# A state scan whose entering product is made by two engines in turn

### What does this kernel compute?

```python
def _selective_scan(u, dt, A, B, C, D, reverse=False):
    dA = jnp.einsum('bld,dn->bldn', dt, A)
    dB_u = jnp.einsum('bld,bld,bln->bldn', dt, u, B)
    ...
    dA_shift = jnp.pad(dA[:, 1:], ((0, 0), (0, 1), (0, 0), (0, 0)))
    dA_cum = jnp.exp(jnp.flip(jnp.cumsum(jnp.flip(dA_shift, 1), 1), 1))
    xs = jnp.cumsum(dB_u * dA_cum, 1) / (dA_cum + 1e-12)
    y = jnp.einsum('bldn,bln->bld', xs, C)
    ...
    return y + u * D
```

### What does the change do?

For the even states all stays with VectorE, with B spread by TensorE. For the odd states GpSimd makes w, from rows of B that were stored to DRAM from `xdbl` and are loaded again spread over the partitions (two transfers of 8 rows, 1 MB each, beside the four of C). w gets 4 buffers in place of 2, and the matmuls that spread B halve in number. GpSimd issues the product of state g + 3 ahead of the product with C of the even state g.

```diff
--- before.py
+++ after.py
@@ -1216,6 +1216,10 @@
         PIECES = 2
         C_sems = Sems(nc, stack, "L1_attn_C")
         C_in = [C_sems(f"in{piece}") for piece in range(2 * PIECES)]
+
+        B_odd = sb("B_odd", [P, D_STATE, T])
+        B_rows = nc.dram_tensor("L1_attn_B_rows", (2, D_STATE, T), F32, kind="Internal").ap()
+        B_in = [C_sems(f"B_in{d}") for d in range(2)]
         half_guard = sb("half_guard", [P, 1])
         centre_out_proj, _ = weight_centring(K, stack, "L1_attn", DC)
 
@@ -1354,17 +1358,21 @@
                 sem = Sems(nc, inner, "L1_attn_dt")
                 own, act_own, soft_done, dt_ready = sem("dve_own"), sem("act_own"), sem("soft_done"), sem("dt_ready")
                 A_exp, product_done, projected = sem("A_exp"), sem("product_done"), sem("projected")
-                halved, stored = sem("halved"), sem("stored")
+                halved, stored, B_stored = sem("halved"), sem("stored"), sem("B_stored")
                 block = inner.enter_context(nc.Block())
 
                 @block.sync
                 def _(sp):
+                    for d in range(2):
+                        sp.dma_start(B_rows[d], xdbl[d][0:D_STATE]).then_inc(B_stored, 16)
                     for d in range(2):
                         sp.wait_ge(halved, d + 1)
                         sp.dma_start(C_rows[d], half_rows[d][D_STATE:]).then_inc(stored, 16)
                     n = D_STATE // PIECES
                     for d in range(2):
-
+                        sp.wait_ge(B_stored, 32)
+                        sp.dma_start(B_odd[:, d * n:(d + 1) * n], B_rows[d, 1::2].unsqueeze(0).to_broadcast([P, n, T])
+                                     ).then_inc(B_in[d], 16)
                         sp.wait_ge(stored, 32)
                         for piece in range(PIECES):
                             at = slice(piece * n, (piece + 1) * n)
@@ -1441,14 +1449,14 @@
                                              start=(side == 0 and c == 0), stop=False, skip_group_check=True)
         with ExitStack() as loops:
             r, z, state = (sb(n, [P, 4, DC, T], loops) for n in ("r", "z", "state"))
-            w = sb("w", [P, 2, DC, T], loops)
-            scan_states(K, A, dt, after_dt, udt, rows, select, half_guard, C, C_in, r, w, state, z, gate)
+            w = sb("w", [P, 2, 2, DC, T], loops)
+            scan_states(K, A, dt, after_dt, udt, rows, select, half_guard, B_odd, B_in, C, C_in, r, w, state, z, gate)
         norm_of_centred(K, "L1_attn_norm", K.bank[0], [
             (W("out_proj")[:, c * P:(c + 1) * P], gate[:, c]) for c in range(DC)],
             on_pool=lambda pool: clear_head_buffers(K, pool, Sems(nc, stack, "L1_attn_heads")("cleared")))
 
 
-def scan_states(K, A, dt, after_dt, udt, rows, select, half_guard, C, C_in, r, w, state, z, gate):
+def scan_states(K, A, dt, after_dt, udt, rows, select, half_guard, B_odd, B_in, C, C_in, r, w, state, z, gate):
 
 
     nc = K.nc
@@ -1458,7 +1466,9 @@
     a_bank, y_bank = K.bank[0:2] + K.bank[7:8], K.bank[6]
     NA = len(a_bank)
 
-    B_bank = [K.bank[2 + g // 2 % 2][:, g % 2 * T:(g % 2 + 1) * T] for g in range(G)]
+
+    B_bank = {g: K.bank[2 + g // 4 % 2][:, g // 2 % 2 * T:(g // 2 % 2 + 1) * T] for g in range(0, G, 2)}
+    entering = lambda g: w[:, g % 2, g // 2 % 2]
     by_chunk = lambda bank: bank[:].rearrange("p (c s) -> p c s", c=DC)
     wide = lambda ap: ap.unsqueeze(1).to_broadcast([P, DC, T])
     per_piece = G // len(C_in)
@@ -1466,7 +1476,8 @@
     with ExitStack() as stack:
         sem = Sems(nc, stack, "L1_attn_scan")
         B_done, a_done = sem("B_done"), sem("a_done")
-        w_done, state_done, z_done, tanh_done = sem("w_done"), sem("state_done"), sem("z_done"), sem("tanh_done")
+        even_entered, odd_entered = sem("entered_by_dve"), sem("entered_by_pool")
+        state_done, z_done, tanh_done = sem("state_done"), sem("z_done"), sem("tanh_done")
         weighted, summed = sem("weighted"), sem("summed")
         block = stack.enter_context(nc.Block())
 
@@ -1475,8 +1486,8 @@
             def spread_B(pair):
                 if pair >= 2:
 
-                    pe.wait_ge(w_done, 2 * (pair - 1))
-                for g in (2 * pair, 2 * pair + 1):
+                    pe.wait_ge(even_entered, 2 * (pair - 1))
+                for g in (4 * pair, 4 * pair + 2):
                     d, n = steps[g]
                     last = nc.tensor.matmul(B_bank[g], select[:, n, :], rows[d][:], start=True, stop=True)
                 last.then_inc(B_done, 1)
@@ -1488,8 +1499,8 @@
 
             spread_B(0)
             for g in range(G + 3):
-                if g % 2 == 0 and g + 2 < G:
-                    spread_B(g // 2 + 1)
+                if g % 4 == 0 and g + 4 < G:
+                    spread_B(g // 4 + 1)
                 if g >= 3:
                     add(g - 3)
             centre_tokens(K, a_bank[0])
@@ -1531,10 +1542,10 @@
         def _(dve):
             def enter(g):
                 d, n = steps[g]
-                dve.wait_ge(B_done, g // 2 + 1)
-                if g >= 2:
-                    dve.wait_ge(state_done, g - 1)
-                nc.vector.tensor_tensor(w[:, g % 2], wide(B_bank[g]), udt[d][:], ALU.mult).then_inc(w_done, 1)
+                dve.wait_ge(B_done, g // 4 + 1)
+                if g >= 4:
+                    dve.wait_ge(state_done, g - 3)
+                nc.vector.tensor_tensor(entering(g), wide(B_bank[g]), udt[d][:], ALU.mult).then_inc(even_entered, 1)
 
             def guard(g):
                 dve.wait_ge(tanh_done, g + 1)
@@ -1548,13 +1559,13 @@
             for g, (d, n) in enumerate(steps):
                 step = -1 if d else 1
                 flat = lambda ap: ap.rearrange("p c s -> p (c s)")[:, ::step]
-                dve.wait_ge(w_done, g + 1)
+                dve.wait_ge(odd_entered if g % 2 else even_entered, g // 2 + 1)
                 dve.wait_ge(a_done, g + 1)
                 if g >= NS:
                     dve.wait_ge(z_done, g - NS + 1)
-                nc.vector.tensor_tensor_scan(flat(state[:, g % NS]), a_bank[g % NA][:, ::step], flat(w[:, g % 2]),
+                nc.vector.tensor_tensor_scan(flat(state[:, g % NS]), a_bank[g % NA][:, ::step], flat(entering(g)),
                                              0.0, ALU.mult, ALU.add).then_inc(state_done, 1)
-                if g + 1 < G:
+                if g % 2 == 1 and g + 1 < G:
                     enter(g + 1)
                 if g >= 1:
                     guard(g - 1)
@@ -1564,7 +1575,19 @@
 
         @block.gpsimd
         def _(pool):
+            def enter(g):
+                d, n = steps[g]
+                if g == d * D_STATE + 1:
+                    pool.wait_ge(B_in[d], 16)
+                if g >= 4:
+                    pool.wait_ge(state_done, g - 3)
+                nc.gpsimd.tensor_tensor(entering(g), wide(B_odd[:, g // 2]), udt[d][:], ALU.mult
+                                        ).then_inc(odd_entered, 1)
+
+            enter(1)
             for g in range(G):
+                if g % 2 == 0 and g + 3 < G:
+                    enter(g + 3)
                 if g % per_piece == 0:
                     pool.wait_ge(C_in[g // per_piece], 16)
                 pool.wait_ge(z_done, g + 1)
```

### What does the profiler show before the change?

How to read it: one execution, slowest core, us unless ns; L and a number is a source line. 1 busy time by engine, 2 the same in 40 slices (tenths; PEclk the granted TensorE clock), 3 DMA queues, 4 the chain that set the end, 5 groups by cost and what they waited for, 6 DMA issues and landing times. The chain is left out here.

```text
span 555.2 us, 7809 instructions; the slowest of 8 cores (526.5 to 555.2 us)
## 1 busy us (share of the span) xinstructions
PE 440.1 (79%) x2633; PEld 263.6 (47%) x2633; DVE 294.1 (53%) x683; ACT 267.1 (48%) x634; POOL 158.3 (29%) x301
## 2 busy tenths in 40 slices
PE   6799778177777697778597797888798989879886
PEld 5377545022221453446453464543454366658564
DVE  2552344899998265317575465542244146536632
ACT  2471147698884248271268233452135334534524
POOL 0565236455556411010311171110111022404220
PEclk9888857577776998899998888777666678887888
DMA  8400030900000300121420101000400040000000
GB/s 230 139 1 1 6 100 24 281 1 1 0 1 0 94 3 2 47 90 63 119 76 2 46 3 29 3 1 1 156 0 2 1 139 18 2 0 1 1 1 9
DMA packets 4135, 23.57 MB, mean 42 GB/s; under 512 B 480, under 2 KB 1280, under 8 KB 2560
## 3 DMA queue, kind: packets, MB, share of 16 engines
q1 hardware_dynamic: 4096, 23.08, 13.5%
HBM read 22.91 MB, written 0.16 MB: 42 GB/s over the span
## 5 line engine op out<-in xcount | busy, mean ns | idle before, releaser
L233 PE MATMUL bank<-minus_rows,ident_bf 128*128 128x256 bf16 x382 | 65.9, 317 | 8.7 <-PEq L146 6.4
L1486 PE MATMUL bank<-L_attn_z,const 128*128 128x512 f32 x64 | 49.2, 861 | 22.1 <-POOL L_attn_z L1571 21.9
L233 PEld LDWEIGHTS bank<-minus_rows,ident_bf 128*128 128x128 bf16 x382 | 40.7, 112 | 37.0 <-issue 26.7
L1571 POOL TENSOR_TENSOR L_attn_z<-L_attn_z,L_attn_C 128x512 f32<-128x512 f32 x32 | 40.8, 1277 | 37.1 <-DVE L_attn_z L1544 37.1
L1555 DVE TENSOR_TENSOR_SCAN L_attn_state<-bank,L_attn_w 128x512 f32<-128x512 f32 x32 | 38.9, 1217 | 0.1
L1521 ACT ACTIVATE L_attn_r<-L_attn_after_dt,L_attn_half_guard,L_attn_A 128x256 f32<-128x256 f32 x64 | 34.8, 591 | 6.6 <-DVE L_attn_z L1544 6.5
L1486 PEld LDWEIGHTS bank<-L_attn_z,const 128*128 128x128 f32 x64 | 12.3, 241 | 47.8 <-POOL L_attn_z L1571 47.8
L860 ACT ACTIVATE L_xattn_core_probs<-bank 128x512 f32<-128x512 f32 x48 | 25.9, 596 | 11.6 <-PE bank L772 11.6
L1511 ACT ACTIVATE bank<-L_attn_dt,L_attn_A 128x255 f32<-128x255 f32 x64 | 27.7, 463 | 0.8
L934 DVE CUSTOM_DVE_ANT_0 L_xattn_core_logits<-bank,L_xattn_mask 128x256 f32<-128x256 f32 x64 | 23.1, 420 | 8.6 <-PE bank L735 8.6
L2605 POOL TENSOR_TENSOR L_ffn_part<-L_ffn_part 128x256 f32<-128x256 f32 x16 | 11.5, 726 | 54.5 <-DVE L_ffn_part L2564 54.5
(11 more groups left out here) (520 smaller groups left out, 989.0 us busy)
## 6 DMA issues: line engine op xcount, KB each, us to landing
weights<-in_pack_L_ffn SPq DMA_DIRECT2D x2, 2118.5 KB, 8.9
L_attn_C<-L_attn_C_rows SPq DMA_DIRECT2D x4, 1024.0 KB, 12.4
weights<-in_pack_L_ffn SPq DMA_DIRECT2D x1, 2472.0 KB, 11.7
weights<-in_pack_L_attn SPq DMA_DIRECT2D x2, 768.0 KB, 10.5
weights<-in_pack_L_xattn SPq DMA_DIRECT2D x1, 1411.5 KB, 7.3
const<-in_pack_const SPq DMA_DIRECT2D x1, 1346.0 KB, 12.2
weights<-in_pack_L_attn SPq DMA_DIRECT2D x1, 1289.5 KB, 5.7
weights<-in_pack_L_xattn SPq DMA_DIRECT2D x1, 1088.0 KB, 7.3
```

The source lines that it names most:

```text
L233: K.nc.tensor.matmul(K.bank[bank][:, 0:2 * P], K.ident_bf, K.minus_rows[:].rearrange("p t c -> p (t c)"), start=True, stop=True, skip_grou ...
L1486: nc.tensor.matmul(y_bank[:], ident, z[:, g % NS].rearrange("p c s -> p (c s)"), start=False, stop=(g == G - 1), skip_group_check=True).th ...
L1571: nc.gpsimd.tensor_tensor(z[:, g % NS], z[:, g % NS], wide(C[:, g]), ALU.mult).then_inc(weighted, 1)
```

### How long did it take before?

| | |
|---|---|
| time, three runs | 541.38 us median (540.82, 541.38, 550.42) |
| span of the profiled execution, slowest of 8 cores | 555.2 us |
| spans of the 8 cores in it | 526.5 to 555.2 us |
| busy over the whole span | PE 440.1 us (79%), DVE 294.1 us (53%), ACT 267.1 us (48%), POOL 158.3 us (29%) |
| first and last start of a scan (L1555) in it | 104.9 and 176.2 us |
| granted TensorE clock in 104 to 142 us, 142 to 178 us | 0.67, 0.74 |

### Did it help?

The edit cost 1.6% of the run time.

| | before | after |
|---|---|---|
| time, median | 541.10 us (4 runs) | 549.71 us (4 runs) |
| ratio after to before, 95% interval | | 1.0155 (1.0090 to 1.0221) |
| the same again, beside other runs of before | 542.13 us (17 runs) | 549.63 us (7 runs), ratio 1.0173 (1.0120 to 1.0225) |
| first to last scan, every core | 71.2 to 71.3 us | 76.2 us |
| last udt product to first scan (starts), by core | 2.8 to 2.9 us | 2.9 to 7.9 us, mean 5.6 us |

The kernel is slower by 8.6 us (1.6%) by the medians, and by 7.5 us in the second comparison. Both intervals lie above 1, and both reach past 1.02, so it stays open whether the loss is over 2%.

A forecast was written before the change was run, and what follows sets the result against it. The prediction took VectorE to set the pace in the scan stage, with guards and GpSimd's products taking turns after the change. At 4.9 us a pair, 16 pairs lose 4.5 us: 541.4 + 4.5, about 546 us, range 536 to 553.

The forecast's parts named there:

- VectorE sets the pace, and the change takes 0.58 us from every second state: Scan stage: VectorE takes 2.31 us a state; with nothing else moved, a pair falls from 4.62 to 4.04 us.
- The guard would have to wait for GpSimd's products: Scan stage: guards and three GpSimd products share each pair, 5.03 us without overlap, taken as 4.9; 4.5 us lost.
- The extra transfers land before they are needed: Loads of B: 2 MB beside 4 MB arrive in time; no cost added, small delay of first C possible.
- The other side, two engines that don't exclude each other, about 533 us: Scan stage: no turn-taking on these forms, a pair takes 4.04 to 4.2 us, 8 us gained; no separate chance given.

### Why was the prediction right in its main step and short by one term?

The prediction was 546 us, range 536 to 553, most likely within 2%; the time is 549.7, a loss of 8.6 us (7.5 when measured again) where 4.5 were forecast. The second cause below had no term in the sum; that the time still fell inside the range is owed to the range's width. The main cause of the loss is that VectorE and GpSimd take turns when both read two SBUF tensors: the guard (the instruction that makes the guarded state z from the tanh r and the state) has to wait for GpSimd's products, and the scan of the 32 states went from 71.2 to 76.2 us, 5.0 us, on every core. The second cause is a late start of the scan by the way the rows of B are loaded, about 2.3 us.

**VectorE sets the pace, and the change takes 0.58 us from every second state: right for the kernel before.** Its products fell from 21.3 to 10.6 us. After the change VectorE still shows almost no idle time (0.4 us ahead of the 32 scans), but a guard that waits counts as busy there: the 32 guards went from 21.9 to 35.6 us. With that wait gone, a pair of states went from 4.60 us before to 4.34, so not all of the 0.58 came through; the scan then waited for ScalarE's decay in places (0.36 us in one).

**The guard would have to wait for GpSimd's products: right, and its price nearly so.** The prediction read this from one place just before the scan, where an instruction of 256 elements on VectorE took 0.88 us and one on GpSimd 1.09, side by side, and read it as these two taking turns with one another. Two more lines of that trace put it a little differently:

```profile
96.98 0.42 DVE L1413 SCALAR_TENSOR_TENSOR L_attn_dt<-L_attn_dt,L_attn_spare 128x256 f32<-128x256 f32 x1
...
97.45 0.69 DVE L1421 TENSOR_TENSOR_SCAN L_attn_after_dt<-L_attn_ones,L_attn_dt 128x255 f32<-128x255 f32 x1
```

The same VectorE instruction took 0.42 us while GpSimd was idle, so the one of 0.88 us did wait, and it ended 0.28 us after GpSimd's product (98.93 against 98.65). GpSimd's product began at 97.56, inside a scan of VectorE with two SBUF tensors (97.45 to 98.14), so its 1.09 us are more likely a wait for that scan than for the instruction of 0.88 us. The reading of turns holds; which instruction GpSimd waited for is read from one trace and not shown by a run.

The guards of the changed kernel take 0.68 to 1.49 us, 1.116 in the mean, where they took 0.686; the two read at 117.74 and 120.27 us end 0.55 and 0.54 us after GpSimd's product. The sum was 5.03 us a pair of states without overlap and 4.9 with some; measured are 5.00 for the pair read and 76.2 / 15.5 = 4.92 over the whole scan, against 71.2 / 15.5 = 4.60 before. The 4.5 us forecast for it came out as 5.0. Two runs settle the mechanism. With r moved to PSUM, so that the guard reads only one SBUF tensor, and GpSimd's work and order unchanged, the guards took 0.665 to 0.682 us, one of them wholly inside a product of GpSimd, and the scan 67.3 us. The same move in the kernel before left its scan at 71.1 to 71.2 us.

The Trainium skill, page "SBUF — State Buffer", section "Who interferes with whom", says that a VectorE instruction with two SBUF inputs contends with a GpSimd instruction that reads SBUF, that one with at most one SBUF input, outside the 2-port modes, does not, and that the shared pair of ports is an exclusive lock. The traces agree on each: guard against product as above, scans with the decay in PSUM at 1.21 us beside GpSimd, and in the pair read the guards' ends 0.55 and 0.54 us behind the product's.

**The extra transfers land before they are needed: true, but the wrong question, and this is the step that failed.** The prediction put their cost at nothing. No engine is seen waiting for the rows of B. What waited was the start of the scan: the loads read rows of 1 KB with a gap between them, 2272 packets under 2 KB in that stretch, and the issue of the last two loads behind them held SyncE for 7.6 to 9.9 us, by core. The scan's block starts only when SyncE has issued its last load: on seven of eight cores the first scan started 1.8 us after that issue ended. So it started 2.9 to 7.9 us after the start of the last udt product, against 2.9 us before. The prediction counted when data would land and not how long the issuing engine is held. The kernel before with these transfers alone took 544.5 us against 542.1, ratio 1.0050 (1.0004 to 1.0096). With the rows packed in DRAM the same bytes went in 963 packets in place of 2786, the scan started 2.8 to 2.9 us after the start of the last udt product on every core, and the scan itself stayed at 76.2 us.

**The other side, two engines that don't exclude each other, about 533 us:** with the transfers packed and r in PSUM the kernel took 538.1 us, ratio 0.9922 (0.9864 to 0.9980). By the medians that is a gain of 4.4 us, and not the 8 us of this rival: a pair took 67.3 / 15.5 = 4.34 us and not 4.04 to 4.2. In the trace the scan waits there for a decay that comes late because r has two buffers and not four; a run with four was not made, so this reason is not shown.

How much of the late start comes through to the slowest core's time is not settled. With the transfers alone the scan started 3.9 us later in the mean and the time grew by 2.3, with an interval of 0.2 to 5.2 us; with the packed rows alone the time (548.7 us, ratio to before 1.0178 against 1.0155) shows no gain.

### What carries over to other kernels?

Before work goes from VectorE to GpSimd, list for every instruction that will stand beside it how many SBUF tensors it reads: here a guard of two SBUF tensors that came up during GpSimd's product ended about 0.55 us after it, where alone it takes 0.68, and one operand in PSUM took the wait away with GpSimd's order unchanged. Another order was not tried. Look at the mean duration of one instruction (0.686 us before, 1.116 after) and not at idle time, since the time that a guard waited for GpSimd counted as busy.

A load that spreads rows over the partitions has two costs, the time until it lands and the time that the loads behind it hold the issuing engine. Count its contiguous runs as well as its bytes, and look at what starts only when the issuing engine is through.

### What did the runs show of the hardware that was not expected?

The issue of a load is not of fixed length. Two loads of 1 MB each in runs of 8 KB took SyncE 1.05 us together behind other loads in such runs, and 9.25 and 9.68 us behind loads in rows of 1 KB; most of the wait falls on later loads, which are themselves well shaped. Over the 8 cores of the changed kernel's profile the last two loads held SyncE for 7.6 to 9.9 us. The delay of the scan ran from none to 5.0 us and did not follow the length of the hold (the longest, 9.9 us, came with a delay of 2.0): it followed when the hold ended, against when the other engines were ready.

GpSimd's products start 1.22 us apart when nothing comes between (116.18 and 117.40) though each shows 1.27, so its recorded spans overlap a little; with a guard between they start 1.90 and 1.89 us apart. That makes the pair 1.22 + 1.90 + 1.89 = 5.01 us: products and guards follow one another with almost nothing between them.
